# VectorE's order within a slot, two buffers for squares, and TensorE's order by rows of work

**Trace summary.** The page is one execution under the profiler, slowest core; times in us unless marked ns, Lnnn a source line. Parts: engine busy times, 40 slices in busy tenths (PEclk is TensorE's granted clock), DMA queues, the critical chain, the costliest instruction groups (busy, mean ns, idle before and its releaser), DMA issues.

```text
span 641.1 us, 18120 instructions; the slowest of 8 cores (634.5 to 641.1 us)
## 1 busy us (share of the span) xinstructions
PE 595.7 (93%) x6240; PEld 443.2 (69%) x6240; DVE 510.3 (80%) x1954; ACT 508.6 (79%) x1685; POOL 506.8 (79%) x642
## 2 busy tenths in 40 slices
PE   5747989999999999999999999999999999999984
PEld 4514667767777777777767777767777777777763
DVE  3376869887989888889878899788899788888745
ACT  1316868979898988998988998988998989988861
POOL 1038978898789899889898889889889898989711
PEclk8858989999999999999999999999999999999997
DMA  6811121251121251221251221251221211111100
GB/s 152 211 35 37 52 75 51 61 147 51 40 75 52 69 148 43 66 58 44 68 149 39 69 57 50 69 142 47 62 57 50 72 50 40 40 49 41 46 18 21
DMA packets 60238, 43.33 MB, mean 68 GB/s; under 512 B 16118, under 2 KB 59252, under 8 KB 60148
## 3 DMA queue, kind: packets, MB, share of 16 engines
q1 hardware_dynamic: 60148, 42.18, 25.3%
HBM read 18.23 MB, written 0.33 MB: 29 GB/s over the span
## 4 chain that ended last, share of the span: by engine, by line
PE 78%; DVE 5%; SPq 4%; ACT 4%; DMA 4%; issue 2%; POOL 1%; POOLq 0%; ACTq 0%
PE bank L882 28%; PE bank L1032 10%; PE bank L997 8%; PE bank L1018 7%; PE bank L970 7%; PE bank L983 7%; PE bank L911 7%; PE bank L933 2%; DMA vs_memory<-raw_memory 2%; DMA scales<-in_k_scale 2%; ACT probs L813 2%; DVE rot_memory L612 1%; SPq L319 1%; ACT square L767 1%; SPq L308 1%
## 5 line engine op out<-in xcount | busy, mean ns | idle before, releaser
L882 PE MATMUL bank<-wqkv,X 128*128 128x512 f32 x480 | 218.1, 536 | 14.0 <-DVE rot_memory L612 10.6
L677 POOL TENSOR_TENSOR rnorm<-sumsq,half_neg 128x8 f32<-128x8 f32 x120 | 204.9, 1707 | 0.0
L813 ACT ACTIVATE probs<-scores,rowmin 128x96 f32<-128x96 f32 x480 | 173.4, 370 | 1.7 <-DVE rowmin L569 1.5
L612 DVE TENSOR_TENSOR rot_memory<-bank,tables 128x512 f32<-128x512 f32 x240 | 153.9, 682 | 0.9
L653 POOL TENSOR_TENSOR probs<-probs,rsum 128x384 f32<-128x384 f32 x120 | 101.0, 841 | 53.7 <-DVE rsum L552 51.6
L767 ACT ACTIVATE square<-bank 128x512 f32<-128x512 f32 x120 | 71.7, 598 | 65.5 <-PE bank L882 65.3
L569 DVE CUSTOM_DVE_ANT_0 scores<-bank,masks,rnorm 128x96 f32<-128x96 f32 x480 | 120.6, 307 | 1.6 <-PE bank L997 1.6
L547 DVE TENSOR_REDUCE sumsq<-square 128x8 f32<-128x512 f32 x120 | 82.2, 685 | 44.6 <-ACT square L767 43.0
L882 PEld LDWEIGHTS bank<-wqkv,X 128*128 128x128 f32 x480 | 74.6, 191 | 40.4 <-issue 13.1
L668 POOL TENSOR_TENSOR rot_memory<-rot_memory 128x256 f32<-128x256 f32 x120 | 89.4, 745 | 13.2 <-DVE rot_memory L612 13.2
L813 ACT ACTIVATION_READ_ACCUMULATOR probs<-scores,rowmin 128x1 f32 x480 | 94.1, 196 | 0.0
(11 more groups left out here) (91 smaller groups left out, 753.9 us busy)
## 6 DMA issues: line engine op xcount, KB each, us to landing
vs_memory<-raw_memory SPq DMA_DIRECT2D x120, 96.0 KB, 2.0
wqkv<-in_Wqkv SPq DMA_DIRECT2D x24, 384.0 KB, 6.1
vs_memory<-raw_memory SPq DMA_DIRECT2D x120, 64.0 KB, 2.1
wo<-in_Wo SPq DMA_DIRECT2D x6, 512.0 KB, 5.8
vs_memory<-raw_memory SPq DMA_DIRECT2D x96, 32.0 KB, 1.9
w<-in_W SPq DMA_DIRECT2D x6, 341.0 KB
w<-in_W SPq DMA_DIRECT2D x6, 128.0 KB
vs_memory<-no_keys SPq DMA_DIRECT2D x24, 32.0 KB, 1.9
```

The costliest lines, as they stand in the source:

```text
L612: last = dve.tensor_tensor(rot[:, r, :, side * QH:(side + 1) * QH, :], heads[:, side, None, :, :].broadcast_to([P, 2, QH, DH]), tab[:, sid ...
L677: pool.tensor_tensor(rnorm[:, u % NORM_RING, :], sumsq[:, r, 1, :], half_neg[:, 0:2 * QH], ALU.pow).then_inc(rnorm_done, 1)
L813: last = act.activation(probs[:, u % PROB_RING, h, :], scores[:, u % SCORE_RING, h, :], ACT.Exp, bias=rowmin[:, u % SCORE_RING, h:h + 1], ...
L882: return pe.matmul(dst, X[:, WIN + t * P:WIN + (t + 1) * P], wqkv[:, l % 2, j, columns].rearrange("p a n -> p (a n)"), start=True, stop=True)
```

**Starting point.**

| | us |
|---|---|
| runs | 638.44 and 654.83, median 646.64 |
| profiled execution, own time | 643.72 |
| its span (slowest core; all cores 634.5 to 641.1) | 641.1 |
| TensorE busy (its weight loads) | 595.7 (443.2) |
| VectorE, ScalarE, GpSimd busy | 510.3, 508.6, 506.8 |
| TensorE busy in the stretch 100 to 600 us | 494.68 of 500 |
| TensorE idle before the projections, waiting for rotations | 10.6 |

**Reference program.**

```python
def ref(x, Wqkv, q_scale, k_scale, Wo, ln_g, ln_b, W1, b1, W2, b2):   # DIM 128, DEPTH 6, 16 heads of 64, WINDOW 32
    for i in range(DEPTH):
        x = attn_layer(shift_tokens(x), Wqkv[i], q_scale[i], k_scale[i], Wo[i]) + x
        x = ffn_layer(shift_tokens(x), ln_g[i], ln_b[i], W1[i], b1[i], W2[i], b2[i]) + x
    return x

def attn_layer(x, Wqkv, qs, ksc, Wo):
    q, k, v = jnp.split(x @ Wqkv, 3, -1)             # then split into heads
    q = l2norm(q) * qs                               # t / max(norm(t), 1e-12)
    k = l2norm(k) * ksc
    q = q * cos * scale + rotate_half(q) * sin * scale
    k = k * cos * inv + rotate_half(k) * sin * inv   # inv = 1 / scale
    return local_attention(q, k, v) @ Wo             # softmax(8 q k^T, window of 32 back), then v

def ffn_layer(x, g, bln, W1, b1, W2, b2):
    a, gate = jnp.split((layernorm(x) * g + bln) @ W1 + b1, 2, -1)
    return a * gelu(gate) @ W2 + b2

x = x + layernorm(linear_attention(layernorm(x)))    # 32 heads of 4, group norm, projection
x = x + layernorm(ref(layernorm(x), ...))            # x is 4 x 1024 x 128
```

**Change tried.** VectorE's slot now has q's sum of the unit before, the rotation (which itself waits for the square), then after the feed-forward steps the sum of squares and its floor of 1e-24, which GpSimd did before. The square has two buffers, and ScalarE waits for the sum of squares of two units before. In slots with gelus ScalarE squares ahead of them. TensorE does the outputs' projection, v's projection and the feed-forward's transposes and products ahead of the scores, and the scores and head outputs come last.

```diff
--- before.py
+++ after.py
@@ -153,7 +153,7 @@
 
 
         masks = sb("masks", [P, TILES, GK])
-        square = sb("square", [P, 2 * QH, DH])
+        square = sb("square", [P, 2, 2 * QH, DH])
         sumsq = sb("sumsq", [P, ROT_RING, 2, 2 * QH])
         rnorm = sb("rnorm", [P, NORM_RING, 2 * QH])
         rot = rot_memory[:].rearrange("p (r c h d) -> p r c h d", r=ROT_RING, c=2, h=2 * QH)
@@ -544,7 +544,32 @@
 
                     r = u % ROT_RING
                     dve.wait_ge(square_done, u + 1)
-                    dve.tensor_reduce(sumsq[:, r, 0, :], square[:], AX.X, ALU.add).then_inc(ssq_done, 1)
+                    dve.tensor_reduce(sumsq[:, r, 0, :], square[:, u % 2], AX.X, ALU.add).then_inc(ssq_done, 1)
+
+            def rotate(u):
+                l, t, j = parts(u)
+                r = u % ROT_RING
+                dve.wait_ge(square_done, u + 1)
+
+                if t == 0:
+                    dve.wait_ge(tables_set, (l + 1) * TILES)
+                tab = tables[:, l % 2, t]
+                heads = QK_PS[:].rearrange("p (s h d) -> p s h d", s=2, h=QH)
+                for side in range(2):
+                    last = dve.tensor_tensor(rot[:, r, :, side * QH:(side + 1) * QH, :],
+                                             heads[:, side, None, :, :].broadcast_to([P, 2, QH, DH]),
+                                             tab[:, side, :, None, :].broadcast_to([P, 2, QH, DH]), ALU.mult)
+                last.then_inc(rot_done, 1)
+
+            def sum_q(u):
+                q_cos, q_sin = (halves(u, part, 0) for part in range(2))
+                dve.wait_ge(rot_done, u + 1)
+                dve.tensor_tensor(q_cos, q_cos, q_sin[:, :, ::-1, :], ALU.add).then_inc(qsum_done, 1)
+
+            def floor_sums(u):
+                r = u % ROT_RING
+                dve.wait_ge(ssq_done, u + 1)
+                dve.tensor_scalar(sumsq[:, r, 1, :], sumsq[:, r, 0, :], 1e-24, None, ALU.max).then_inc(floor_done, 1)
 
             def invert_sums(n):
                 if (u := unit(n, RSUM_LAG)) is not None:
@@ -576,9 +601,11 @@
                     stats(f)
                 if result(n, "stats") == 0:
                     result_stats(0)
+                if (u := unit(n, K_LAG)) is not None:
+                    sum_q(u)
+                if n < UNITS:
+                    rotate(n)
                 if (f := chunk(n, 4)) is not None:
-                    if squares_first(n):
-                        sum_squares(n)
                     residual(f)
                     invert_sums(n)
                     if f % NCH == 0 and f // NCH < DEPTH - 1:
@@ -593,26 +620,9 @@
                     if unit(n, Y_LAG) == UNITS - 1:
                         write_y(UNITS - 1)
                     gated(f, 1)
-                if not squares_first(n):
+                if n < UNITS:
                     sum_squares(n)
-                if (u := unit(n, K_LAG)) is not None:
-
-                    q_cos, q_sin = (halves(u, part, 0) for part in range(2))
-                    dve.wait_ge(rot_done, u + 1)
-                    dve.tensor_tensor(q_cos, q_cos, q_sin[:, :, ::-1, :], ALU.add).then_inc(qsum_done, 1)
-                if (u := unit(n, 0)) is not None:
-                    l, t, j = parts(u)
-                    r = u % ROT_RING
-
-                    if t == 0:
-                        dve.wait_ge(tables_set, (l + 1) * TILES)
-                    tab = tables[:, l % 2, t]
-                    heads = QK_PS[:].rearrange("p (s h d) -> p s h d", s=2, h=QH)
-                    for side in range(2):
-                        last = dve.tensor_tensor(rot[:, r, :, side * QH:(side + 1) * QH, :],
-                                                 heads[:, side, None, :, :].broadcast_to([P, 2, QH, DH]),
-                                                 tab[:, side, :, None, :].broadcast_to([P, 2, QH, DH]), ALU.mult)
-                    last.then_inc(rot_done, 1)
+                    floor_sums(n)
                 if n == RESULT_SLOTS["sum"][0]:
                     result_sum(0)
                 if (f := chunk(n, 1)) is not None:
@@ -661,8 +671,6 @@
                 if (u := unit(n, K_LAG)) is not None:
 
                     r = u % ROT_RING
-                    pool.wait_ge(ssq_done, u + 1)
-                    pool.tensor_scalar(sumsq[:, r, 1, :], sumsq[:, r, 0, :], 1e-24, None, ALU.max).then_inc(floor_done, 1)
                     k_cos, k_sin = (halves(u, part, 1) for part in range(2))
                     pool.wait_ge(rot_done, u + 1)
                     pool.tensor_tensor(k_cos, k_cos, k_sin[:, :, ::-1, :], ALU.add).then_inc(ksum_done, 1)
@@ -764,7 +772,8 @@
             def take_squares(n):
                 if (u := unit(n, 0)) is not None:
                     act.wait_ge(proj_done, u + 1)
-                    act.activation(square[:].rearrange("p h d -> p (h d)"), QK_PS[:], ACT.Square).then_inc(square_done, 1)
+                    wait(act, ssq_done, u - 1)
+                    act.activation(square[:, u % 2].rearrange("p h d -> p (h d)"), QK_PS[:], ACT.Square).then_inc(square_done, 1)
 
             def straighten(c):
 
@@ -785,11 +794,10 @@
                     keep_input(1)
                 if not squares_first(n):
                     keep_o(n)
+                    take_squares(n)
                 if (f := chunk(n, 3)) is not None:
                     gelu(f, 0)
                     gelu(f, 1)
-                if not squares_first(n):
-                    take_squares(n)
                 if (u := unit(n, PT_LAG)) is not None:
                     act.wait_ge(pT_done, u + 1)
                     act.activation(pT[:, u % PT_RING], VP_PS[0:GK, :], ACT.Copy).then_inc(pT_kept, 1)
@@ -984,29 +992,6 @@
                                             rot[:, u % ROT_RING, 0, 2 * c:2 * c + 2].rearrange("p h d -> p (h d)"),
                                             ident[:])
                     last.then_inc(qkT_done, 1)
-                if (u := unit(n, S_LAG)) is not None:
-                    l, t, j = parts(u)
-                    if n <= O_LAG:
-                        pe.wait_ge(qk_kept, u + 1)
-
-                    wait(pe, min_done, u)
-                    for c in range(QH // 2):
-                        for side, g in TURNS:
-                            rows = slice(64 * side, 64 * side + 64)
-                            keys = t * P + g * GQ
-                            last = pe.matmul(S_PS[side][g * GQ:(g + 1) * GQ, c * GK:(c + 1) * GK],
-                                             qk_sb[rows, j, c, WIN + keys:WIN + keys + GQ],
-                                             qk_sb[rows, j, 2 + c, keys:keys + GK], start=True, stop=True)
-                    last.then_inc(s_done, 1)
-                if n < UNITS and (f := chunk(n, 3)) is not None:
-                    up(f, 2)
-                if (u := unit(n, V_LAG)) is not None:
-                    l, t, j = parts(u)
-
-                    wait(pe, pT_kept, through(n, PT_LAG))
-                    if n <= PT_LAG:
-                        wait(pe, v_kept, u)
-                    project(VP_PS[:, 0:QC], l, t, j, slice(2, 3)).then_inc(v_done, 1)
                 if (u := unit(n, Y_LAG)) is not None:
                     l, t, j = parts(u)
                     if unit(n, QT_LAG) is None:
@@ -1019,6 +1004,33 @@
                                          start=(j == 0 and c == 0), stop=(j == QUADS - 1 and c == 1))
                     if j == QUADS - 1:
                         last.then_inc(y_done, 1)
+                if n < UNITS and (f := chunk(n, 3)) is not None:
+                    up(f, 2)
+                if (u := unit(n, V_LAG)) is not None:
+                    l, t, j = parts(u)
+
+                    wait(pe, pT_kept, through(n, PT_LAG))
+                    if n <= PT_LAG:
+                        wait(pe, v_kept, u)
+                    project(VP_PS[:, 0:QC], l, t, j, slice(2, 3)).then_inc(v_done, 1)
+                if (f := chunk(n, 0)) is not None:
+                    to_tokens(f)
+                if (f := chunk(n, 2)) is not None:
+                    up(f, 0)
+                if (u := unit(n, S_LAG)) is not None:
+                    l, t, j = parts(u)
+                    if n <= O_LAG:
+                        pe.wait_ge(qk_kept, u + 1)
+
+                    wait(pe, min_done, u)
+                    for c in range(QH // 2):
+                        for side, g in TURNS:
+                            rows = slice(64 * side, 64 * side + 64)
+                            keys = t * P + g * GQ
+                            last = pe.matmul(S_PS[side][g * GQ:(g + 1) * GQ, c * GK:(c + 1) * GK],
+                                             qk_sb[rows, j, c, WIN + keys:WIN + keys + GQ],
+                                             qk_sb[rows, j, 2 + c, keys:keys + GK], start=True, stop=True)
+                    last.then_inc(s_done, 1)
                 if (u := unit(n, O_LAG)) is not None:
                     if n >= UNITS:
```

(28 more changed lines are left out.)

**Outcome.** New time over old: 1.0127, so slower.

The changed kernel is slower: 649.87 us (median of 11 runs) against 642.59 us (median of 10), a ratio of 1.0127 with a 95% interval of 1.0093 to 1.0162. Ratio and interval leave out executions in which the cores of one half of the chip were granted a lower clock; the two medians, which include them, have a quotient of 1.011. The profiled execution took 652.61 us, with spans of 639.7 to 650.8 us.

A forecast was written before the change was run, and what follows sets the result against it. It took TensorE, hardly ever idle in a loop of 120 slots, as the bound, with a second path equally long; -12 - 6 + 5 + 2 = -11 us from about 640 us gave 629 us, range 614 to 644 us.

The forecast's parts named there:

- the gelus behind the square cost perhaps 2 us more: Slots with gelus: feed-forward's first product and the gelus behind ScalarE's square were to cost perhaps 2 us more in all.
- the way to be slower: ScalarE, squaring first, frees v's bank and feed-forward inputs about 1 us late in some 18 chunks: about 655 us; slower 0.14.
- TensorE's order by rows of work: TensorE's slot: three changes between 128-row and smaller work instead of four, 0.10 us x 120 = 12 us saved.
- The 4.01 us slot: The slot without feed-forward work, from one q and k projection to the next, from which the forecast read TensorE's times.
- The wait for v's bank: v's projection waits for ScalarE's copy to free its bank: about 0.03 to 0.05 us a slot, 4 to 6 us in all.
- The second path: Projection to rotation, as long as TensorE's path; taking the two sums out lets TensorE use its shorter order.
- the first slots and the feed-forward: TensorE's waits for rotations in the first slots and beside feed-forward work: removing them may give another 6 us.

**Why the prediction was wrong.**

The prediction said 629 us, 11 us below an undisturbed run; the kernel took 649.87 us, 7.3 us above the kernel before (1.0127, 1.0093 to 1.0162).

**The main cause.** In the slots with gelus the changed ScalarE squares before the gelus. The square has to wait for TensorE's q and k projection, and the 1.28 us load of the Gelu table, which ran during that wait before, now comes behind the square. The gelus end 3.91 us into the slot instead of 2.17, and TensorE stands waiting before the third feed-forward product (10.9 us in 15 waits from 100 to 600 us, none before). The slots went from 5.69 to 6.53 us with two tiles and from 5.06 to 5.96 us with one, 13.7 us in 16 slots. With ScalarE's old order put back alone, the kernel took 0.9947 of the kernel before in place of 1.0127; with only the table load drawn forward, by an unread Gelu ahead of the square, 0.9897. With TensorE's old order put back alone it took 1.0100, so TensorE's order isn't the cause; with VectorE's part alone put into the kernel before, the gelu slots stayed at 5.69 and 4.97 us, so VectorE's isn't either.

Part by part, on cores with a mean clock of about 0.97: VectorE's part took 6.3 us off the way from the first to the 120th projection and left the tail behind it as it was; TensorE's order took 0.9 us off the first and added 3.0 us to the tail; ScalarE's order added 10.8 us and took 0.4 us off the tail. That is 3.6 + 2.6 = 6.2 us, near the 7.3 us between the medians. The kernels before and after were traced on the first chip, the two in between on the second.

**The step that failed** is the term "the gelus behind the square cost perhaps 2 us more", which also held the feed-forward's first product. It was sized without the table load; 13.7 us were measured for the gelu slots, 10.8 us net of what the square's new place gave to other slots. The prediction did name this place as the way to be slower, about 1 us in each of some 18 chunks, and the measured 0.84 to 0.90 us in 16 slots is near that; but it named late buffers, not the table load, and gave it too little weight. The load stands in the timeline of before as a line of its own, in each gelu slot between the copy of the outputs and the first gelu, and it is the longest line of ScalarE there. The Trainium skill (ScalarE: Activation LUTs, What ACT_TABLE_LOAD costs) puts the load at about 1283 ns, and the traces agree with 1.28 us; to that it adds about 1380 ns of drain for each switch, which these traces don't show: the square ended at 255.25 us, the load ran from 255.27 to 256.55, and the gelu began at 256.56.

**TensorE's order by rows of work** was forecast at 0.10 us in each of 120 slots, -12 us, for one change less between 128-row and smaller work. That such a change costs 0.10 us was right: a projection holds TensorE for 0.96 us behind the 96-row outputs and for 0.86 us behind a 128-row transpose. The count was wrong, as the step from the 64-row scores to the 96-row outputs, counted as a change, costs nothing that the traces show. So two of four changes went, some 0.2 us in a plain slot. The Trainium skill (TensorEngine Tiling (Array Packing), Key Properties) says that changing the tiling mode drains the engine; the traces agree with a cost between 128-row and smaller work, and show none from scores to outputs. The multiplication by 120 was wrong too. Slots behind a transpose had only three changes already (4.01 us before, 4.03 to 4.14 after), and others got longer by something else: a layer with the gelus first took 93.89 us in the new TensorE order and 93.92 in the old one. The 4.01 us slot on which the prediction rested was one of those behind a transpose; the usual slot was 4.08 to 4.14 us. On cores with a mean clock over 0.95 the span was 633.7 us with TensorE's new order and 630.6 us with the old one, both without ScalarE's new order: in the end TensorE's order cost 3 us, by the tail below.

**The wait for v's bank** was forecast at 0.03 to 0.05 us in a slot, 4 to 6 us in all. The wait was there, but it cost more than its length. In plain slots v's projection starts 0.05 us after ScalarE's copy ends and only 0.01 us late, but its weight load can't start before the wait is over; where the bank is free early the load starts 0.21 us ahead of the projection. The projection holds TensorE for 0.63 us in place of 0.53. That is 0.11 us in a plain slot and, with smaller amounts in other slots, 1.6 us in a layer, so near 10 us in six (an estimate from the slots of layers 1 to 5). It ate half of what the tile order gave: plain slots went from 4.11 us to 4.03 us under the same VectorE order. That the forecast for such a slot, 0.05 to 0.07 us less, came near the 0.08 us measured was luck: each of its two terms was half or less of what was measured.

**The second path** (projection, square, sum of squares, q's sum, rotation) was said to be as long as TensorE's own, since the rotation ended 0.10 us before the next projection. It was not what held the plain slots back: with VectorE's new slot alone the rotation ended 0.6 to 1.0 us before the next projection in the slots 0, 1, 2 and 13, where it had been 0.10 to 0.15 us, and they went from between 4.11 and 4.13 us to 4.11 us. Two ends that lie close together say only that neither can be much shorter. Whether TensorE's shorter order could have been used without VectorE's part wasn't run. What VectorE's order gave is what the prediction put down for the first slots and the feed-forward, 6 us: layer 0 fell by 4.8 us and each later layer by at most 0.6 us, 6.3 us in the first 120 slots on cores with an undisturbed clock, and 5.2 us in the span of such cores (635.8 to 630.6 us). In the time of the whole kernel, measured where the clock was lower in the first layers, it was less: 653.39 us against 656.15.

**Not foreseen:** the tail, 2.7 us longer. It is longer with TensorE's new order (41.6 to 42.6 us in three kernels) and not with the old one (39.1 to 39.6 in three), whatever ScalarE and VectorE do. TensorE's timeline of the kernel after, core 0, near the end, with VectorE's first gated product of the last chunk as the last line:

```profile
629.80 0.61 PE L1003 MATMUL bank<-oT,wo 128*128 128x128 f32 x4
631.11 0.33 PE L904 MATMUL bank<-ident,Y 128*128 128x128 f32 x1 [0.70 <-DVE Y L531]
631.27 1.03 PE L919 MATMUL bank<-fxn,w 128*85 128x256 f32 x4
...
636.46 0.48 PE L911 MATMUL bank<-ident,fnorm 128*128 128x128 f32 x1 [1.52 <-DVE fnorm L485]
...
638.57 0.64 PE L1058 MATMUL bank<-ident,raw_memory 128*128 128x128 f32 x2
...
642.13 0.86 DVE L495 SCALAR_TENSOR_TENSOR hidden<-bank,fcols,gate 128x128 f32<-128x128 f32 x3
```

The transpose of the last chunk now stands ahead of the third product of the chunk before it and makes it wait 0.70 us for VectorE's sum; before, the product came first. From the outputs' projection (629.80) to that chunk's last product it is 3.58 us, 2.54 us before: 1.0 us. The other 1.8 us come a little later. The transposes of the result (638.57) now stand behind a product of the last chunk, 2.11 us after the last chunk's own transpose (636.46) in place of 0.52 us, and VectorE, which normalizes that result first, begins the gated products 5.67 us after it in place of 3.86 us.

**What to carry to other kernels.**

An operation that waits for another engine shouldn't be put ahead of one that brings a table load, unless the load is drawn forward too: the load needs no data, and where it stands behind the wait its 1.28 us come on top. Before one multiplies a saving by the number of iterations, the iterations should be sorted by kind, as the one read may be the odd one; here the plain slot was read from one that had already been spared a change of tile size. A matmul that waits even 0.01 us for its bank can lose ten times that, as its weight load is no longer hidden; a buffer should be free by the time the weight load could start, not the matmul. And in a pipeline the new order must be followed through the slots with extra work and through the end, where a wait put first holds back work that was ready.

**What the runs showed of the hardware.**

A change between 128-row matmuls and those with 64 or 96 rows of work costs TensorE about 0.09 to 0.11 us: transposes ahead of the scores 0.53 us against 0.44, a projection behind the outputs 0.96 against 0.86. Between the 64-row scores and the 96-row outputs no cost was seen (0.49 us from one to the other, as from the scores to v's projection, and the outputs hold TensorE for 0.61 us behind either).

A projection that waits for its bank loses its hidden weight load as well. Ahead of the scores v's projection held TensorE for 0.53 us where ScalarE's copy had ended 0.5 us before it, and for 0.63 us where it had ended 0.05 us before. So in a plain slot two of four changes went and the bank's wait came in: the slot gained 0.08 us.

The Gelu table stays good for Square and Copy: ScalarE squares and copies between the first two gelus and the third with no second load, and goes back to the Exp table with one more load of 1.28 us.
